# A deformable convolution with a mixture of experts: the convolution's bias added in phase B, and the last offset steps and the experts' weight splits moved into the first group's samples

### What does this kernel compute?

```python
x = x + deform_conv(ln_c(x), offset=conv3x3(ln_c(x), offset_w) + offset_b, weight, bias)
# deform_conv: at each of 9 taps, four corners weighted and summed (36 corners per token),
# then a 256 x 256 product per tap, plus bias[256]
t = to_tokens(x)                               # 16384 tokens of 256
n = ln_t(t)
p, e = top_k(softmax(n @ router_w.T), 2);  p = p / p.sum()
t = t + n + sum_e combine[:, e] * (gelu(n @ w1[e] + b1[e]) @ w2[e] + b2[e])
```

### What does the change do?

GpSimd's step in phase A goes: the tokens without the bias are stored to `resid`. In phase B GpSimd adds the bias to the loaded `xres`, once per group between two gathers (before gather 14, in group 0 before gather 26), and the bias is loaded after the bias of the experts has been split, into the same buffer. Steps 34 to 37 of phase A run in group 0 of phase B, one in each of pairs 0 to 3, on all engines. The high and low parts of the experts' weights are split in pairs 4 and 6 (w1) and 8 and 10 (w2) of group 0, where w1 was split among steps 36 and 37 and w2 in pairs 4 and 5. The offsets' buffer moves from the last gather buffer into `moe`.

```diff
+N_BIAS, N_BIAS_0 = SLOTS + 5, SLOTS + 17
+A_OPEN = G + 2
+M_HIGH, M_LOW = (4, 8), (6, 10)
...
-        offs_sb = work[0:OM, 8, 0:ROWS * PX].rearrange("p (r x) -> p r x", r=ROWS)
+        offs_sb = moe[0:OM, 0, 0:ROWS * PX].rearrange("p (r x) -> p r x", r=ROWS)
...
 SyncE, phase A
-                    sp.wait_ge(a_res, i + 1)
+                    sp.wait_ge(a_xt, i + 1)
                     sp.dma_start(resid[ds(i, 1), :, :].rearrange("a p n -> (a p) n"),
-                                 xres_out[q].rearrange("p j c -> p (j c)")).then_inc(s_res[q], 16)
+                                 xtok[q].rearrange("p j c -> p (j c)")).then_inc(s_res[q], 16)
 SyncE, after the steps
-                if i == G + A_LAG - 2:
-                    sp.wait_ge(s_ehi, 1)
-                    sp.wait_ge(s_elo, 1)
-                    sp.dma_start(stage_e, w2).then_inc(s_stage, 16)
             load_resid(0)
+            sp.wait_ge(s_b2, 1)
+            sp.dma_start(cbias, bass.AP(conv_b.tensor, 0, [[0, P], [1, C]])).then_inc(s_cb, 16)
+            sp.wait_ge(s_ehi, 1)
+            sp.wait_ge(s_elo, 1)
+            sp.dma_start(stage_e, w2).then_inc(s_stage, 16)
 GpSimd
-            def phase_a(i, q, first):
-                pool.wait_ge(a_xt, i + 1)
-                if not first:
-                    pool.wait_ge(s_res[q], 8 * (i - q))
-                pool.tensor_tensor(xres_out[q], xtok[q],
-                                   cbias.rearrange("p (a c) -> p a c", a=1).broadcast_to([P, TILES, C]),
-                                   ALU.add).then_inc(a_res, 1)
+            def add_bias(i):
+                pool.wait_ge(s_xr, 16 * (i + 1))
+                pool.tensor_tensor(xres[:, :, :], xres[:, :, :],
+                                   cbias.rearrange("p (a c) -> p a c", a=1).broadcast_to([P, TILES, C]),
+                                   ALU.add).then_inc(s_xb, 1)
...
                 for n in range(TAPS):
-                    if first and n == SLOTS - 1:
-                        pool.wait_ge(a_ot, G)
+                    if n == (N_BIAS_0 if first else N_BIAS):
+                        if first:
+                            pool.wait_ge(s_cb, 16)
+                        add_bias(i)
 ScalarE
-            for i in range(G, G + O_LAG):
+            for i in range(G, A_OPEN):
                 phase_a(i, i % 2)
...
-            experts_high(0)
-            act.activation(b2_hi, b2_sb[:, :], ACT.Copy).then_inc(s_b2hi, 1)
...
-                    if first and m == 4:
-                        experts_high(1)
+                    if first and A_OPEN + m < G + O_LAG:
+                        phase_a(A_OPEN + m, (A_OPEN + m) % 2)
+                    if first and m in M_HIGH:
+                        experts_high(M_HIGH.index(m))
+                    if first and m == M_HIGH[0]:
+                        act.activation(b2_hi, b2_sb, ACT.Copy).then_inc(s_b2hi, 1)
 VectorE
-            for i in range(G, A_STEPS):
-                if i == G + A_LAG - 1:
-                    experts_low(0)
...
+            for i in range(G, A_OPEN):
                 phase_a(i, i % 2)
...
-                    dve.wait_ge(s_xr, 16 * (i + 1))
+                    dve.wait_ge(s_xb, i + 1)
...
-                    if first and m == 5:
-                        experts_low(1)
+                    if first and A_OPEN + m < A_STEPS:
+                        phase_a(A_OPEN + m, (A_OPEN + m) % 2)
+                    if first and m in M_LOW:
+                        experts_low(M_LOW.index(m))
+                    if first and m == M_LOW[0]:
+                        bias_parts()
 TensorE
-            for i in range(G, A_STEPS):
+            for i in range(G, A_OPEN):
                 phase_a(i, i % 2)
-            pe.wait_ge(a_set, G)
             pe.wait_ge(s_cwlo, 5)
-            pe.wait_ge(s_b2, 1)
...
+                    if first and A_OPEN + m < A_STEPS:
+                        phase_a(A_OPEN + m, (A_OPEN + m) % 2)
```

More of the change, by code:

```diff
@@ L80, in tok4 @@
             return work[:, s:s + 1, :].rearrange("p s (j c) -> p (s j) c", j=TILES)
-        xtok, xnorm, xres_out = [tok4(2), tok4(3)], [tok4(4), tok4(5)], [tok4(6), tok4(7)]
-        offs_sb = work[0:OM, 8, 0:ROWS * PX].rearrange("p (r x) -> p r x", r=ROWS)
+        xtok, xnorm = [tok4(2), tok4(3)], [tok4(4), tok4(5)]
         samp = sb("samp", [P, 2, 2, C])
@@ L104, in build @@
         b1_sb = sb("b1_sb", [P, NE, 2])
-        b2_sb = sb("b2_sb", [3 * NE, C])
+        cbias_sb = sb("cbias_sb", [P, C])
+        cbias, b2_sb = cbias_sb[:, :], cbias_sb[0:3 * NE, :]
         small = sb("small", [P, 380])
@@ L130, in build @@
         samp_flat = samp[:, :, :, :].rearrange("p a q c -> p (a q c)")
-        cbias, zero_sb = samp_flat[:, 0:C], samp_flat[:, C:C + ENTRY]
+        zero_sb = samp_flat[:, C:C + ENTRY]
         sel = cst[0:OM, C_SEL:C_PART].rearrange("p (x o) -> p x o", x=3)
@@ L140, in build @@
         a_t1 = sem("a_t1"); a_xt = sem("a_xt"); a_ve = sem("a_ve"); a_std = sem("a_std"); a_nb = sem("a_nb"); a_xn = sem("a_xn")
-        a_res = sem("a_res"); a_t2 = sem("a_t2"); a_hi = sem("a_hi"); a_lo = sem("a_lo")
+        a_t2 = sem("a_t2"); a_hi = sem("a_hi"); a_lo = sem("a_lo")
         a_oc = sem("a_oc"); a_os = sem("a_os"); a_ot = sem("a_ot"); a_off = sem("a_off"); a_pos = sem("a_pos"); a_set = sem("a_set")
@@ L148, in build @@
         s_neg = sem("s_neg"); s_slp = sem("s_slp"); s_stat = sem("s_stat"); s_ident = sem("s_ident")
-        s_conv = sem("s_conv"); s_ev = sem("s_ev"); s_xr = sem("s_xr")
+        s_conv = sem("s_conv"); s_ev = sem("s_ev"); s_xr = sem("s_xr"); s_xb = sem("s_xb"); s_cb = sem("s_cb")
         s_ve = sem("s_ve"); s_std = sem("s_std"); s_nb = sem("s_nb"); s_tn = sem("s_tn"); s_tnT = sem("s_tnT")
@@ L231, in _ @@
             load_x(1, 1)
-            sp.dma_start(cbias, bass.AP(conv_b.tensor, 0, [[0, P], [1, C]])).then_inc(s_bias, 16)
             NC_, NO_ = KK * CC * C, KK * CC * OC
@@ L342, in _ @@
                     pool.memset(edge.bitcast(f32), 0.0).then_inc(s_zero, 1)
-            pool.wait_ge(s_bias, 16 * 6)
-            def phase_a(i, q, first):
-                pool.wait_ge(a_xt, i + 1)
-                if not first:
-                    pool.wait_ge(s_res[q], 8 * (i - q))
-                pool.tensor_tensor(xres_out[q], xtok[q],
-                                   cbias.rearrange("p (a c) -> p a c", a=1).broadcast_to([P, TILES, C]),
-                                   ALU.add).then_inc(a_res, 1)
[L353 to L357, removed]
             pool.wait_ge(s_tabz, 16 * 4 * B)
@@ L398, in phase_a @@
                     if not isinstance(i, int) or i >= 2:
-                        act.wait_ge(a_res, i - 1)
+                        act.wait_ge(s_res[q], 8 * (i - q))
                     act.activation(xtok[q], ps[:, 0:2, :].rearrange("p b (j c) -> p (b j) c", c=C), ACT.Copy).then_inc(a_xt, 1)
@@ L424, in phase_a @@
                     act.wait_ge(a_oc, o + 1)
+                    if isinstance(i, int) and o == 0:
+                        act.wait_ge(s_cwlo, 3)
                     if not isinstance(i, int) or o >= 1:
@@ L438, in _ @@
                 if i == O_LAG:
-                    act.wait_ge(s_bias, 16 * 6)
+                    act.wait_ge(s_bias, 16 * 5)
                 phase_a(i, i % 2)
@@ L675, in experts_low, with bias_parts @@
                                   ALU.subtract).then_inc(s_elo, 1)
-            for i in range(G, A_STEPS):
-                if i == G + A_LAG - 1:
-                    experts_low(0)
[L681 to L686, removed]
+            def bias_parts():
+                dve.wait_ge(s_b2hi, 1)
+                dve.tensor_scalar(b2_sb, b2_sb, cst[0:3 * NE, C_PART:C_PART + 1], None,
+                                  ALU.mult).then_inc(s_b2raw, 1)
+                dve.wait_ge(s_b2raw, 1)
+                dve.scalar_tensor_tensor(b2_parts, b2_hi.bitcast(f32), cst[0:3 * NE, C_PART + 1:C_PART + 2],
+                                         b2_sb, ALU.mult, ALU.add).then_inc(s_b2, 1)
+            for i in range(G, A_OPEN):
                 phase_a(i, i % 2)
@@ L1080, in _ @@
             pe.wait_ge(s_elo, 2)
+            pe.wait_ge(s_b2, 1)
             phase_b(1, True, True, False)
```

### What did one profiled run look like?

One profiled execution on the slowest core, in us unless ns is written; L12 is line 12 of the kernel. 1 busy time (PEld: TensorE's weight loads), 2 busy tenths in 40 slices (PEclk: granted clock), 3 DMA queues, 4 the chain that ended last, 5 costly groups with the idle time before them and its releaser, 6 DMA issues.

```text
span 3134.2 us, 73433 instructions
## 1 busy us (share of the span) xinstructions
PE 3004.0 (96%) x22688; PEld 2777.5 (89%) x22688; DVE 2832.6 (90%) x7881; ACT 2055.5 (66%) x3818; POOL 1456.9 (46%) x1198
## 2 busy tenths in 40 slices
PE   5886799999999999999999999999999999999998
PEld 5776699999999999999999999999999999999997
DVE  6898999999999999999999999999999999999984
ACT  5554566666766666666667666766666666676664
POOL 3232744545455554454554455444545445544430
PEclk9998999999999999999999999999999999999999
DMA  9997867777777767766767777677767777767750
GB/s 283 283 266 231 316 230 233 231 231 233 230 233 235 230 224 231 236 226 233 232 228 237 232 231 231 226 231 230 232 231 231 232 231 232 234 225 231 233 166 14
DMA packets 248292, 719.81 MB, mean 230 GB/s; under 512 B 41627, under 2 KB 75315, under 8 KB 247867
## 3 DMA queue, kind: packets, MB, share of 16 engines
q0 software_dynamic: 165888, 604.05, 58.8%
q1 hardware_dynamic: 82363, 115.24, 12.0%
HBM read 647.54 MB, written 71.65 MB: 229 GB/s over the span
## 4 chain that ended last, share of the span: by engine, by line
PE 78%; DVE 9%; issue 5%; ACT 4%; SPq 1%; DMA 1%; DVEq 1%; POOL 0%; ACTq 0%
PE ps L971 23%; PE ps L986 21%; PE ps L1002 19%; PE ps L946 9%; DVE samp L699 3%; ACT moe L496 2%; PE ps L1043 2%; PE ps L959 1%; DVE moe L737 1%; PE ps L1055 1%; DVE xres L599 1%; DMA sets<-xres 1%; DVE small L721 1%; ACT h_hi L508 1%; SPq L266 1%
## 5 line engine op out<-in xcount | busy, mean ns | idle before, releaser
L375 POOL DMA_INDIRECT work<-table,set_b x576 | 699.6, 1215 | 680.1 <-DVE samp L699 569.3
L375 POOL DMA_INDIRECT work<-table,set_a x576 | 678.0, 1177 | 705.8 <-DVE samp L699 591.0
L542 ACT ACTIVATE sT_hi<-ps 128x512 fp32r<-128x512 f32 x576 | 343.8, 597 | 808.0 <-PE ps L946 807.9
L971 PE MATMUL ps<-cw,sT_hi 128*128 128x256 f32 x4608 | 864.3, 284 | 0.2 <-ACT sT_lo L469 0.2
L971 PEld LDWEIGHTS ps<-cw,sT_hi 128*128 128x128 f32 x4608 | 745.0, 189 | 44.2 <-DVE sT_lo L705 2.2
L986 PE MATMUL ps<-tnT_hi,big 128*128 128x512 f32 x2048 | 766.8, 415 | 1.8 <-ACT moe L511 1.8
L1002 PE MATMUL ps<-big,h_hi 128*128 128x256 f32 x4096 | 744.7, 280 | 6.1 <-DVE moe L737 6.0
L699 DVE SCALAR_TENSOR_TENSOR samp<-work,set_a,samp 128x256 f32<-128x256 f32 x1728 | 721.4, 477 | 5.0 <-ACT samp L463 1.9
L699 DVE SCALAR_TENSOR_TENSOR samp<-work,set_b,samp 128x256 f32<-128x256 f32 x1728 | 717.9, 478 | 4.2 <-ACT samp L463 1.4
L971 PE MATMUL ps<-cw,sT_lo 128*128 128x256 f32 x2304 | 652.3, 283 | 0.0
L1002 PEld LDWEIGHTS ps<-big,h_hi 128*128 128x128 f32 x4096 | 638.0, 188 | 15.6 <-issue 5.4
(11 more groups left out here) (113 smaller groups left out, 3360.4 us busy)
## 6 DMA issues: line engine op xcount, KB each, us to landing
table<-work SPq DMA_DIRECT2D x128, 256.0 KB, 5.1
work<-in_x SPq DMA_DIRECT2D x32, 512.0 KB, 5.6
resid<-work SPq DMA_DIRECT2D x32, 512.0 KB, 5.7
xres<-resid SPq DMA_DIRECT2D x32, 512.0 KB, 4.4
out<-moe SPq DMA_DIRECT2D x64, 256.0 KB, 2.7
work<-table,set_a POOLq DMA_INDIRECT x576, 5.3
work<-table,set_b POOLq DMA_INDIRECT x576, 5.2
moe<-in_w SPq DMA_DIRECT2D x2, 2048.0 KB, 8.5
```

What stands on the lines that cost most here:

```text
L375: pool.indirect_dma_start(out=work[:, n % SLOTS, :], out_offset=None, in_=table_flat, in_offset=bass.IndirectOffsetOnAxis(ap=set_sb[n // H ...
L542: act.activation(sT_hi[:, m % 2, :, :, :].rearrange("p q k n -> p (q k n)"), bank(m % 2), ACT.Copy).then_inc(s_shi, 1)
L971: ins = pe.matmul(ps[:, 2 + j // 2, (j % 2) * C:(j % 2 + 1) * C], h[:, m % 2, q, k, :], cw[:, t, k, part * C:(part + 1) * C], start=t == 0 ...
```

### How fast was the old version?

| | |
|---|---|
| time, median of three runs (lowest to highest) | 3135.04 us (3134.07 to 3135.96) |
| span of the profiled execution | 3134.2 us |
| busy: TensorE, VectorE, ScalarE, GpSimd | 96%, 90%, 66%, 46% |
| mean granted TensorE clock, share of full speed | 0.993 |
| bytes moved by DMA | 719.81 MB, mean 230 GB/s |

### What happened to the run time?

The kernel now needs 2.1% more time.

| | before | after |
|---|---|---|
| time, median of four runs each (us) | 3135.26 | 3200.74 (3196.87 to 3202.54) |
| span of the profiled execution (us) | 3134.2 | 3197.8 |
| ratio of times, 95% interval | | 1.0207 (1.0193 to 1.0222) |

What follows compares the result with a forecast made beforehand. It took TensorE as full in phase B, and in phase A VectorE's path held by the add, then DMA at 7.5 us a step; 3135 - 19 (phase A) + 2 (change-over) + nothing (phase B) = 3118 us, range 3096 to 3132.

Steps and rivals of the forecast that it cites:

- nine of which run ahead, so I expect nothing from it: Phase B: the add, issued once a group between gathers, nine of which run ahead, was expected to cost nothing.
- its own first step: Phase A: GpSimd's add holds a 72-column VectorE operation for 2.19 us, against 0.20 us, costing VectorE about 2 us a step.
- strongest way to the other side: Phase B: the add holds a short VectorE operation 2 us in each of 31 groups, +62 us; slower by over 0.2%: 0.08.
- -19 us was forecast: Phase A: without the add a step falls from 8.2 to 7.5 us on some 27 steps, -19 us.
- first half of the mechanism: Phase A: taking out the add frees VectorE of about 2 us lost in each step, on the path setting the step.
- DMA's 7.5 us and TensorE's 7.0 us: Phase A: busy times per step, DMA with unchanged bytes, that keep the step from falling by all of 2 us.
- +2 us was forecast: Change-over to phase B: -4 us for idle time filled and +6 us for new waits, +2 us.
- +6 us for all new waits: Change-over: coordinate chains wait on the store before, ScalarE on the late load of the second weights; +6 us together.
- idle time that would be filled: Change-over: samples can start at about 292 us, not 312.0 us; -4 us for idle time filled.
- the wait of each coordinate chain on the store before it: Change-over, group 0: each of four coordinate chains waits on the store of the one before; part of the +6 us.

### Why was the prediction wrong?

**The main cause.** The change made the kernel 65 us slower because GpSimd's bias add, once per group in phase B, runs beside the corner operations of pair 3 (VectorE's weighting of the gathered corners), and one of these is held until the add has ended: it took 2.83 us, and four of them 4.02 us, against 1.66 us. TensorE, which sets phase B's time (busy 894.6 of 900 us before), turns the samples of that pair only 0.6 us after they are ready, so it had to wait for VectorE; a group went from 86.6 to 88.5 us, and the 31 intervals from group 0 to group 31 gave +55 us. From 900 to 2700 us TensorE waited 43.3 us for such samples, where before no such wait is listed. That it is the add, and its place, is shown by two runs. With the bias left out the kernel took 3141.4 us. With the add eight gathers later, beside pair 7, it took 3142.8 us, though VectorE was held there too (24 us in a window of 900 us). The kernel before took 3134.5 us beside these two, so 57 us or more of the 65 us are gone in both.

**The step that failed: "nine of which run ahead, so I expect nothing from it".** This was the forecast for the add in phase B. It looked at what the add does to the gathers, and there it was right: from 900 to 2700 us ScalarE's first corners, which read the gathered rows, had no idle time before them. It did not ask what runs on VectorE beside the add in its new place, although its own first step rested on the same thing in the old one, a VectorE operation held for 2 us by the same add. The prediction's strongest way to the other side named that, as a short operation held for 2 us in each of 31 groups, +62 us; +55 us came. That this is so near is in part luck: what was held is a corner operation, its hold cost 2.36 us, and 0.6 us of that was covered. Corner operations are over half of VectorE's time (963 of 1800 us in phase B), so that the add could hardly miss one. So a chance of 0.08 for a slower kernel was far too low: VectorE was 90% busy, and whether the hold costs time was a question of the slack at pair 3, 0.6 us, which could be read from the trace of before.

The Trainium skill has the rule, in "SBUF — State Buffer", section "Who interferes with whom": a VectorE instruction with two inputs in SBUF contends with a GpSimd instruction that reads SBUF, and copies and scalar operations in a two-port mode contend with GpSimd as well. The traces agree: the corner operation reads two tensors in SBUF and was held for 2.36 us, the scalar operation on 72 columns took 2.19 us beside the add and 0.20 us without (the trace does not tell its mode).

**Phase A: -19 us was forecast, -4 us came.** The first half of the mechanism was right: the operation that the add held went back to 0.20 us, and VectorE's work fell from 47 to 36 us in 50. The step that was mis-sized is the floor to which a step of phase A could fall. I took DMA's 7.5 us and TensorE's 7.0 us; the next limit was neither, but a wait at 8.0 us: the corner weights' single buffer is free again only when its store has landed, and SyncE issued that store 3.2 us late, behind four table stores. VectorE waited 1.9 us a step for it, where before the change it did not wait. With this store issued by GpSimd (in a kernel with the add beside pair 7 and the change-over of the kernel before) a step took 7.45 us and the kernel 3118.5 us, against 3131.9 us with SyncE issuing it. The step then agrees with the forecast of 7.5 us, but not by its reason as far as is shown: the DMA engines were busy for 0.95 of 7.45 us, 7.1 us, with unchanged bytes, and VectorE still waited 1.1 us for the store. That this kernel took the 3118 us that were forecast for the change is chance too, as its other terms are not the forecast's.

The page "DMA: Bandwidth & Descriptors" of the Trainium skill says, under "Rules for kernel authors", that issuing from several engines gives no more bandwidth and only saves the issuers' time. The trace agrees: the bytes a second rose from 270 to 291 GB/s only as the same bytes were moved in a step of 7.45 us and not 8.03 us, and what was gained is an earlier issue, 0.7 us after the store is ready and not 3.2 us.

**Change-over: +2 us was forecast, +12.4 us came.** The stretch is that from ScalarE's first copy of step 31 to the first evacuation of group 0. Samples did start earlier (289 us, not 312 us). VectorE's waits in the stretch rose from 12 to 23 us: among them 8.9 us for the first gather, in which nothing else was left to do, since steps 34 to 37 stood behind it in VectorE's order; and 7.5 us for a first corner that ScalarE could not make while it waited for the experts' second weights and converted them; their load was issued at 334.8 us and not at 307.9 us. The second wait was in the forecast, at too little (+6 us for all new waits); the first was taken for idle time that would be filled; the wait of each coordinate chain on the store before it, also forecast, came to 0.2 us. With the old change-over put back the kernel took 3131.9 us, against 3142.8 us with the new one, the add beside pair 7 in both. In this stretch 7.2 us went by that, and 4.2 us over the kernel before stayed, whose cause is open.

The three parts, -4.0 + 12.4 + 55.2 us, make up the difference of the two spans.

### What carries over to other kernels?

Before work is moved to GpSimd or along its program, list what VectorE runs beside it: in this kernel an add of 2.4 us took 2.3 us from VectorE too, and it was free only where VectorE was further ahead of the bounding engine (1 us still to spare beside pair 7, 0.6 us before the hold at pair 3), which the timeline shows pair by pair. When an operation on a step's path is taken away, look for the next wait in the same loop, a single buffer and the issue order of its queue above all, and not only at the busy shares. Work that is put behind a wait in an in-order program can't fill that wait.

### What did the runs show of the hardware?

That the place alone decides was not expected to be so clean: the same add of 2.4 us cost 1.9 us a group beside pair 3 and nothing measurable beside pair 7 (3142.8 us against 3141.4 us without any). The operation that was held is recorded as starting ahead of the add, 0.13 us at pair 3 (917.15 and 917.28 us) and 0.46 us at pair 7 (922.89 and 923.35 us), and it ended 0.3 us after the add in both: by these records it was not spared for having started first. And the four table stores of 256 KB kept SyncE's queue for 4.6 us of each 8 us step, with the DMA engines at 0.93, so that a store of 90 KB behind them held up the step; issued by GpSimd, it took 13 us off the kernel.
